# A new order of the narrow attention's parts, and each pair of its scores computed twice

**Trace summary.** The page is one execution under the profiler, slowest core; times in us unless marked ns, Lnnn a source line. Parts: engine busy times, 40 slices in busy tenths (PEclk is TensorE's granted clock), DMA queues, the critical chain, the costliest instruction groups (busy, mean ns, idle before and its releaser), DMA issues.

```text
span 1372.7 us, 20719 instructions
## 1 busy us (share of the span) xinstructions
PE 1189.8 (87%) x6570; PEld 717.6 (52%) x6570; DVE 833.0 (61%) x1525; ACT 726.5 (53%) x1540; POOL 205.2 (15%) x232
## 2 busy tenths in 40 slices
PE   2799899998999989689999997849999988887896
PEld 1566555665556657656676684513333333444454
DVE  3677777777777775556666633347879554564011
ACT  2677777777777774024444402316767455555221
POOL 2000000000000002321111123210111011222122
PEclk9999999999999999969999998959979568899898
DMA  4001000001000000112222100133212011120000
GB/s 106 27 28 37 30 27 27 27 32 35 27 27 27 31 23 11 56 40 80 71 76 80 53 1 0 47 97 69 62 16 78 0 43 39 34 51 0 0 16 16
DMA packets 61169, 53.11 MB, mean 39 GB/s; under 512 B 15775, under 2 KB 44383, under 8 KB 61120
## 3 DMA queue, kind: packets, MB, share of 16 engines
q1 hardware_dynamic: 60112, 48.94, 12.6%
q0 software_dynamic: 1008, 3.53, 0.9%
HBM read 27.05 MB, written 7.66 MB: 25 GB/s over the span
## 4 chain that ended last, share of the span: by engine, by line
PE 71%; issue 12%; DVE 7%; ACT 4%; POOL 3%; DMA 1%; SPq 1%; DVEq 0%; POOLq 0%; ACTq 0%
PE score_pair L830 13%; PE out_bank L855 11%; PE pt_bank L841 9%; PE out_bank L1031 7%; PE score_pair L1082 5%; PE pt_bank L1010 4%; PE score_pair L985 3%; PE proj_bank L908 3%; PE proj_bank L804 3%; PE score_pair L796 2%; PE proj_bank L809 2%; PE proj_bank L796 2%; DVE split L1397 2%; DVE arena L1553 2%; ACT split L1226 2%
## 5 line engine op out<-in xcount | busy, mean ns | idle before, releaser
L1425 DVE TENSOR_REDUCE nmax<-score_pair 128x1 f32<-128x512 f32 (+1 forms) x320 | 202.1, 640 | 64.8 <-PE score_pair L830 61.8
L1323 ACT ACTIVATE arena<-pt_bank 128x512 f32<-128x512 f32 (+1 forms) x320 | 174.7, 595 | 123.9 <-PE pt_bank L1010 93.9
L1483 DVE TENSOR_REDUCE nmax<-score_pair 128x2 f32<-128x1024 f32 (+1 forms) x160 | 177.7, 1133 | 75.6 <-PE score_pair L985 49.8
L841 PE MATMUL pt_bank<-ident,arena 128*128 128x128 f32 (+1 forms) x1280 | 190.0, 276 | 0.6 <-ACT pt_sb L1275 0.6
L841 PEld LDWEIGHTS pt_bank<-ident,arena 128*128 128x128 f32 (+1 forms) x1280 | 155.4, 143 | 57.3 <-issue 32.7
L830 PE MATMUL score_pair<-k_turn,split 128*128 128x512 f32 x512 | 176.5, 437 | 6.0 <-DVE k_turn L1408 6.0
L1263 ACT ACTIVATE arena<-score_pair,nmax 128x512 f32<-128x512 f32 x256 | 174.7, 685 | 5.2 <-DVE nmax L1425 3.5
L680 POOL TENSOR_TENSOR rexp<-rden,ones 128x512 f32<-128x512 f32 x64 | 67.8, 1059 | 650.3 <-DVE rden L1439 494.0
L855 PE MATMUL out_bank<-pt_sb,v_sb 128*64 128x512 f32 (+1 forms) x640 | 152.5, 604 | 1.0 <-DVE arena L1455 1.0
L1275 ACT COPY pt_sb<-pt_bank 128x512 f32<-128x512 f32 (+1 forms) x160 | 93.5, 584 | 94.8 <-PE pt_bank L841 94.7
L1446 DVE COPY pt_sb<-pt_bank 128x512 f32<-128x512 f32 (+1 forms) x160 | 109.1, 682 | 55.5 <-PE pt_bank L841 55.4
(11 more groups left out here) (170 smaller groups left out, 1749.2 us busy)
## 6 DMA issues: line engine op xcount, KB each, us to landing
dense<-hT SPq DMA_DIRECT2D x64, 256.0 KB, 2.3
split<-rows_q SPq DMA_DIRECT2D x96, 64.0 KB
wq_st<-in_L_xattn_wq SPq DMA_DIRECT2D x64, 64.0 KB, 1.9
rows_q<-dense SPq DMA_DIRECT2D x16, 256.0 KB, 2.0
k_turn<-rows_k SPq DMA_DIRECT2D x48, 64.0 KB
wk_st<-in_L_xattn_wk SPq DMA_DIRECT2D x32, 64.0 KB, 1.9
wv_st<-in_L_xattn_wv SPq DMA_DIRECT2D x32, 64.0 KB, 1.9
rows_k<-dense SPq DMA_DIRECT2D x8, 256.0 KB, 2.2
```

Source lines behind the costliest of these rows:

```text
L841: last = nc.tensor.transpose(pt_bank[i % 2][0:ph.kp, q * P:(q + 1) * P], probs[:, z, h, q, c * P:c * P + ph.kp], ident[:, :])
L1323: nc.scalar.activation(exps[0:keys, (no - 1) % 16, :], pt_bank[(no - 1) % 2][0:keys, :], ACT.Exp).then_inc(exp_ready, 1)
L1425: nc.vector.reduce_max(nmax[:, a, n * u:(n + 1) * u], src, AX.X, negate=True).then_inc(ph.rowmax, 1)
L1483: nc.vector.reduce_max(dst, src, AX.X, negate=True).then_inc(top_ready, 1)
```

**Old kernel.**

| what | before |
|---|---|
| time, median of 3 runs | 1361.71 us (1355.73 to 1362.19) |
| profiled execution | 1374.47 us, span 1372.7 us |
| mean granted TensorE clock | 0.926 |
| TensorE busy | 1189.8 us, 87% |
| VectorE busy | 833.0 us, 61% |
| ScalarE busy | 726.5 us, 53% |
| GpSimd busy | 205.2 us, 15% |

**Computes.**

```python
# end of layer 0
proj = h @ w_ff1 + b_ff1
a, gate = jnp.split(proj, 2, axis=-1)
x = a * gelu(gate) @ w_ff2 + b_ff2 + x
# layer 1, heads of 8 columns
def mha(q, k, v):
    scores = jnp.einsum('bhqd,bhkd->bhqk', qh, kh) / math.sqrt(D_HEAD)
    attn = jax.nn.softmax(scores, axis=-1)
    return jnp.einsum('bhqk,bhkd->bqhd', attn, vh)
sa = mha(q, k, v) @ w_so + b_so
x = layer_norm(x + sa, ln_g, ln_b)
ca = mha(x @ w_q + b_q, y @ w_k + b_k, y @ w_v + b_v) @ w_co + b_co
x = layer_norm(x + ca, ln_g, ln_b)
```

**Patch.** The templates are rewritten: maxima are turned one slot later, PV and the per-batch parts move to other slots, and cross-attention has its own new placing. The two phases each get one more step at their end, and the overlap of the self-attention's end with the cross-attention's start is redone. The first ten parts now run behind the third feed-forward batch instead of the fourth. In pe_narrow every pair of score matmuls is issued twice into the same two banks, and the semaphore is signalled by the last of the four. No other arithmetic changes.

```diff
+SELF_STEP = """S0@0 T10@2 T11@2 M@1
+    S1@0 T12@2 T13@2 PV2@2 MT@1 QM@1 {1}
+    S2@0 T14@2 T15@2 {2}
+    S3@0 T0@1 T1@1 PV3@2 OC@2 {3}
+    S4@0 T2@1 T3@1 {4}
+    S5@0 T4@1 T5@1 PV0@1 OT@2 ON@2 {5}
+    S6@0 T6@1 T7@1 {6}
     S7@0 T8@1 T9@1 PV1@1 {7}"""
 SELF_BATCH = [
+    {1: "NM0@2 NM1@2", 3: "XT@2 HT@2 KEEP@2"},
+    {3: "QP@-1 QE@-1 QF@-1", 7: "KP@-1 KE@-1 KF@-1 QL@-1"},
+    {1: "KL@-1 QD@-1 KD@-1", 3: "AT@1 AC@1", 7: "VP@-1 VE@-1"},
+    {3: "Y@1 U@1", 4: "BS0@1", 5: "BS1@1", 6: "BA@1 RS@1"},
 ]
+CROSS_STEP = """S0@0 T0@2 MT@1 QM@1 T1@2 PV@3 OC@3 {0} S1@0 T2@2 {1} T3@2 OT@3 ON@3 M@0"""
...
@@ pe_narrow, part S
-                for u in range(2):
+                for u in (0, 1, 0, 1):
@@ tensor_program, layer 0's feed-forward loop
                 for c in range(NF):
                     n = b * NF + c
+                    if c == 2 and b > 1:
+                        pe_turn(pe, 3, b - 2)
...
-                if b == B - 1:
+                if b:
+                    pe_ff0_out(pe, b - 1)
+                if b == B - 2:
                     for kind, i, n in NARROW[:NARROW_EARLY]:
                         pe_narrow(pe, kind, i, n)
-                if b:
-                    pe_ff0_out(pe, b - 1)
-                if b > 1:
-                    pe_turn(pe, 3, b - 2)
```

More of the change, by code:

```diff
@@ L105 @@
 G_SELF, G_ALL = B * NG, 2 * B * NG
[L107 to L113, removed]
+SELF_STEP = """S0@0 T10@2 T11@2 M@1
[5 more added lines that the diff above has]
+    S6@0 T6@1 T7@1 {6}
     S7@0 T8@1 T9@1 PV1@1 {7}"""
 SELF_BATCH = [
[4 rows of a table removed]
-]
-SELF_BATCH[0] = {}
-CROSS_STEP = """S0@0 T0@2 {0} T1@2 PV@3 OC@3 {1} S1@0 MT@1 QM@1 {2} T2@2 T3@2 OT@3 ON@3 {3} M@0"""
[4 rows of a table added]
+]
+CROSS_STEP = """S0@0 T0@2 MT@1 QM@1 T1@2 PV@3 OC@3 {0} S1@0 T2@2 {1} T3@2 OT@3 ON@3 M@0"""
 CROSS_BATCH = [
[L125 to L128, removed]
+    {0: "QP@-1 QE@-1 QF@-1", 1: "Y@2 U@2 QL@-1 QD@-1"},
+    {0: "BS0@2 BS1@2 BA@2 RS@2", 1: "NM0@2 NM1@2"},
+    {0: "XT@2 HT@2 KEEP@2"},
+    {0: "AT@1 AC@1"},
 ]
@@ L175, in narrow_order @@
 def narrow_order():
-    own = [narrow_step(s, 0, G_SELF, s) for s in range(G_SELF + NG)]
-    cross = [narrow_step(s, G_SELF, G_SELF, s) for s in range(G_SELF + NG + 2)]
+    own = [narrow_step(s, 0, G_SELF, s) for s in range(G_SELF + NG + 1)]
+    cross = [narrow_step(s, G_SELF, G_SELF, s) for s in range(G_SELF + NG + 3)]
     out = [("QP", 0, 0), ("QE", 0, 0), ("QF", 0, 0), ("KP", 0, 0), ("KE", 0, 0), ("KF", 0, 0), ("QL", 0, 0), ("QD", 0, 0),
@@ L185, in narrow_order @@
             out += [("QP", B, 0), ("QE", B, 0), ("QF", B, 0), ("QL", B, 0), ("QD", B, 0)]
-    out += braid(own[G_SELF], cross[0])
-    out += braid(own[G_SELF + 1], cross[1])
-    out += braid(own[G_SELF + 2], cross[2] + cross[3])
+    half = len(own[G_SELF]) // 2
+    out += own[G_SELF][:half]
+    out += braid(own[G_SELF][half:], cross[0] + cross[1])
+    out += braid(own[G_SELF + 1], cross[2])
+    out += braid(own[G_SELF + 2], cross[3])
     out += [("XF", B + 2, 0), ("XD", B + 2, 0)]
-    out += braid(own[G_SELF + 3], cross[4] + cross[5])
+    out += braid(own[G_SELF + 3], cross[4])
+    out += braid(own[G_SELF + 4], cross[5])
     out += cross[6] + [("XD", B + 3, 0)]
-    for s in range(7, G_SELF + NG + 2):
+    for s in range(7, G_SELF + NG + 3):
         out += cross[s]
@@ L1370, in scalar_program @@
                 nc.scalar.activation(gelu_sb[:, n % 2, :], pt_bank[n % 2][:, :], ACT.Gelu, bias=cols[:, c:c + 1]).then_inc(gelu_done, 1)
+                if n % NF == 1 and n > 2 * NF:
+                    act_turn(act, 3, n // NF - 2)
                 if n == 3 * NF - 1:
-                    act_turn(act, 3, 0)
-                if n == 4 * NF - 1:
                     for kind, i, m in NARROW[:NARROW_EARLY]:
                         act_narrow(act, kind, i, m)
-            for b in range(1, B):
+            for b in range(2, B):
                 act_turn(act, 3, b)
@@ L1618, in vector_program @@
                                                        ALU.add, ALU.mult).then_inc(f_done, 1)
-                if b == B - 1:
+                if b:
+                    dve_update(dve, 3, b - 1)
+                if b == B - 2:
                     dve.wait_ge(col_scaled, 2)
@@ L1622, in vector_program @@
                         dve_narrow(dve, kind, i, m)
-                if b:
-                    dve_update(dve, 3, b - 1)
             for kind, i, n in NARROW[NARROW_EARLY:NARROW_FIRST]:
```

**Forecast.** TensorE was taken to pace the low-clock stretches, with VectorE's reductions close behind at full clock. The terms 1361.7 - 12 (gap) + 25 (doubled products) - 35 (clock) gave 1340 us, range 1312 to 1378.

**Outcome.** The edit cost 1.3% of the run time.

| what | before | changed |
|---|---|---|
| time, median of 4 runs | 1361.95 us (1355.73 to 1364.61) | 1380.96 us (1370.57 to 1384.35) |
| ratio | 1 | 1.0133, 95% interval 1.0067 to 1.0199 |
| profiled execution, span | 1374.47, 1372.7 us | 1378.71, 1377.0 us |
| TensorE clock in the profiled execution | 0.926 | 0.957 |

The changed kernel is slower by 19 us, outside the range of the forecast.

The account below looks back on a forecast made before the run.

Parts of the forecast that it names:

- smaller gap: Ahead of layer 1's first scores: parts pulled one feed-forward batch earlier take 12 us off TensorE's 19.9 us idle gap.
- doubled products: Layer 1's attention: 256 more self-attention and 64 more cross-attention score matmuls cost 20 and 5 us, +25 us.
- clock: Some 110 us at 0.50 to 0.70: if the denser stream holds 1.00, they run about a third shorter, -35 us.
- The forecast's rival: Layer 1's attention: clock falls as before, doubled pairs cost about 35 + 8 us, 1393 us; slower by over 0.5%: 0.24.

**Why the prediction was wrong.**

The forecast was 1340 us, from 1361.7 - 12 (smaller gap) + 25 (doubled products) - 35 (clock); the changed kernel took 1380.96 us, 1.0133 times the kernel before (1.0067 to 1.0199). A slot, below, is the piece of the list of parts that begins with one score part; T are the products for the transposed scores, whose exponentials ScalarE takes, and the copies are the second computation of each score pair.

**The main cause, and the step that failed.** The forecast gave the new order one term only, the early parts, and took for granted that the rest of it left a slot as long as it was. But the order moves the value products of self-attention from even slots (2, 4, 6) to odd ones (1, 3, 5), where most of the batch's parts on TensorE are too. Then an even slot ends with its two T products, the next slot's two need the same two banks, and TensorE waits for ScalarE's exponentials: 62 times and 30.5 us in all, against 34 times and 12.0 us before, with one exponential of 0.59 us on the chain in every second slot. With only the value products (and the copy behind them) put back on their old slots, the changed kernel fell from 1381 to 1342.9 us. With the scores computed once, the same edit took the new order from 1376.85 to 1345.99 us in two runs at like clocks, 0.944 and 0.943. At full clock a batch of self-attention took 64.2 us in the changed kernel and 54.4 us with the value products back. That term, some +40 us over four batches, is larger than the whole loss.

**The gap: about right.** The forecast took 12 us off the gap ahead of the first scores. It fell from 19.9 to 9.7 us, and the old order with this part of the change alone (the first ten parts of the list one feed-forward batch earlier) took 1350.62 us against 1361.32, ratio 0.9883 (0.9806 to 0.996). The gap of one trace is not exact: with these parts early it was 6.9 to 17.9 us in five traces.

**The doubling: somewhat too large.** The forecast charged 20 us in self-attention and 5 in cross-attention. At full clock the copies took 3.4 to 3.7 us a batch of self-attention, some 14 us over four. In cross-attention they took 0.4 us a batch in the changed kernel's order, under 2 us in all, so that there it did hide most of them. The old order did not: from the first cross-attention score to the last feed-forward it took 131.0 us before and 139.4 us with copies.

**The clock: the mechanism borne out, its size too large.** The forecast said that the denser stream could hold full clock. It did from 920 to 1110 us, where the trace of before had two falls. Single traces are weak evidence for this, as the old order with single scores and the early parts ahead also held 1.00 from 930 to 1070 us. The mean clocks of all runs say it better: in the new order the median was 0.936 with single scores and 0.958 with copies, in the old order 0.941 and 0.950. But -35 us was read from one execution at a mean clock of 0.926 that took 1374.47 us, 13 us above the median from which it was taken off. The 13 further runs of the kernel before lie near a line of -1069 us for 1.0 of mean clock; from 0.941 to the changed kernel's 0.958 this gives an estimate of 18 us, and from 0.926 to 0.957 it would give 33 us. The low stretches of a single trace were priced as if every run had them. So the -35 is a term that was mis-sized, but with 18 us in its place the forecast would still have been a faster kernel, 1357 us.

Put together as an estimate, 1361.7 - 12 (gap) + 16 (copies) - 18 (clock) + 40 (value products' place) - 13 (the rest of the new order: 1.9 us a batch in self-attention, 1.3 in cross-attention) gives 1375 us, 6 us under the measured time. The remainder is open.

With the old order the copies and the clock together lost 12.7 us (1373.41 against 1360.76 us). With the new order and the value products back, the runs with copies (1341.08 to 1358.95 us) and without (1335.03 to 1357.62 us) overlap, so whether the copies pay there stays open. The term that would have told the sign was the slot's. The forecast's rival, at 1393 us, was a clock that falls as before: the time ended on that side while the clock rose, so that rival does not explain the loss either.

**What the trace had shown beforehand.** In 25 of the 32 slots of a batch the old order had something behind the two T products. Nobody waits behind such a slot, and the profile of waits says only that 12.0 us were lost in 34 places. What made it small was the work placed between. The new list has such work in only 16 of the 32. Reading the new template slot by slot, and asking what TensorE does after T14 and T15, after T2 and T3, and after T6 and T7, would have given the wait.

**What to carry to other kernels.**

When an in-order list of parts is rearranged, price every slot anew: with two banks between TensorE and the reader, each pair of products needs other work behind it that lasts about as long as the reader's pass, 0.59 us here, and work that is bunched on every second slot covers only half of them. Before a term is taken from the clock of one trace, compare that execution's time and mean clock with the other runs: here it was 13 us above the median, and the 35 us read from it were some 18. And take a change of several parts apart along its parts: the early parts gave 11 us, the moved value products took 38 us, and the copies were the small term, 13 us in the old order after what the clock gave back.

**What the runs showed of the hardware.**

The clock fell without an idle TensorE. In the kernel before it was 0.99 from 990 to 1000 us with TensorE busy for 9.77 of 10 us, 0.50 from 1000 to 1010 us with 9.41 busy, and back at 1.00 from 1020 us with 8.93 busy; in the changed kernel it held 1.00 from 920 to 1110 us with 8.44 to 9.03 us busy in each 10. The new order with single scores also held 1.00 for most of 930 to 1110 us, and the old order with the early parts ahead from 930 to 1070 us, so the copies are not the only way to it, and what decides is left open. That there are two levels is read from single instructions: in the changed kernel a block of eight value products took 1.94 us at 0.50 (from 1121.78) and 1.07 us at 1.00 (from 944.65). The Trainium skill, TensorE: Matmul & The Clock Gate, section What's actually happening, says that the throttled state is the default and that activity releases it; the trace of before agrees in that the clock stood at 0.50 from 900 to 930 us, behind the empty slice from 890 to 900 us, and was at 1.00 from 940 us, under steady work. The falls with TensorE busy, above, are what it did besides.

The same kernel's mean clock varies from run to run, 0.931 to 0.948 over 13 runs of before, and its time with it, 1369.59 to 1352.18 us. The times lie within some 4 us of a straight line in the clock, so most of the spread goes with it; what moves the clock from run to run is not shown.
